# The shift of a batch norm moves from VectorE to an accumulation in PSUM on TensorE

### What does this kernel compute?

```python
x = layernorm(x + attention(x, adj, adj, Wq, Wk, Wv, Wo))
# second layer
top1 = argmax(x.mean(axis=1) @ router_w + router_b)
out = adj @ (x @ expert_w[top1])
...                                   # mean, var per expert and feature
y = (out - mean[top1]) * rsqrt(var[top1] + 1e-5) * gamma[top1] + beta[top1]
return layernorm(x + relu(y))
```

### What does the change do?

The shift row of each expert is now cut into two parts that TensorE can multiply in its fp32r type: ScalarE writes the rounded row (high part) into all partitions, and VectorE overwrites partitions 32 to 63 with the remainder (low part). A matrix `pick` with ones in rows 0 and 32 adds one partition of each. For every tile TensorE multiplies the scaled tile by the identity in f32 and accumulates pick times the row on it, in one of four PSUM banks. VectorE's z operation reads the sum from PSUM, and the separate shift operation and VectorE's two expert loads per pair are gone.

```diff
--- before.py
+++ after.py
@@ -847,6 +847,8 @@
     N = E * C
     RING = 8
     QUADS = RING // UNROLL
+    SUMS = 4
+    LOW = slice(32, 64)
     with ExitStack() as ctx:
         def sb(name, shape, dt=F32):
             return ctx.enter_context(nc.sbuf_tensor(name, shape, dt))
@@ -863,7 +865,8 @@
         half_n, half_u = sb("half_n", [P, N]), sb("half_u", [P, UNROLL])
         mul_col, m_mul, add_col = sb("mul_col", [P, N]), sb("m_mul", [P, N]), sb("add_col", [P, N])
         diag = sb("diag", [P, 2, N, P])
-        mul_row, add_row = sb("mul_row", [P, E, D]), sb("add_row", [P, E, D])
+        mul_row, add_row = sb("mul_row", [P, E, D]), sb("add_row", [P, E, D], F32R)
+        pick = sb("pick", [P, P], F32R)
         y = sb("n_y", [P, RING, D])
         x1 = sb("n_x1", [P, RING, D])
         z = sb("n_z", [P, RING, D])
@@ -875,6 +878,7 @@
         rstd, nb = sb("n_rstd", [P, 2, UNROLL]), sb("n_nb", [P, 2, UNROLL])
         ps_cols = ctx.enter_context(nc.psum_tensor("ps_cols", [P, 2, N], F32))
         ps_count = ctx.enter_context(nc.psum_tensor("ps_count", [P, E], F32))
+        ps_z = [ctx.enter_context(nc.psum_tensor(f"ps_z{i}", [P, D], F32)) for i in range(SUMS)]
         ps_rows = [ctx.enter_context(nc.psum_tensor(f"ps_rows{i}", [P, D], F32)) for i in range(2)]
 
         gb_in, cols_ps, step, inv_done = sem("gb_in"), sem("cols_ps"), sem("bn_step"), sem("bn_inv_done")
@@ -883,7 +887,8 @@
         y_in = [sem(f"n_y_in{i}") for i in range(RING)]
         x1_in = [sem(f"n_x1_in{i}") for i in range(RING)]
         stored = [sem(f"stored{i}") for i in range(RING)]
-        scaled_done, shifted_done, z_done = sem("scaled_done"), sem("shifted_done"), sem("z_done")
+        scaled_done, sum_ps, z_done = sem("scaled_done"), sem("n_sum_ps"), sem("z_done")
+        add_hi_done, picks = sem("add_hi_done"), sem("picks")
         stats_done, mv_done, ve_done = sem("n_stats_done"), sem("n_mv_done"), sem("n_ve_done")
         rstd_done, nb_done, out_done = sem("n_rstd_done"), sem("nb_done"), sem("n_out_done")
 
@@ -941,6 +946,20 @@
                         mm = pe.matmul(ps_rows[n % 2][:, c * P:(c + 1) * P], ones[:, :],
                                        diag[:, w, e * C + c, :], start=True, stop=True)
                     mm.then_inc(rows_ps, 1)
+
+            pe.wait_ge(picks, 3)
+            pe.wait_ge(rows_done, 2 * E)
+
+            def body(t, s, i, last):
+                e = pe.value_load(expert_row[0:1, bass.ds(t, 1)], min_val=0, max_val=E - 1)
+                pe.wait_ge(scaled_done, t + 1)
+                pe.wait_ge(z_done, t + RING - SUMS + 1)
+                dst = ps_z[s % SUMS][:, :]
+                pe.matmul(dst, ident[:, :], y[:, s], start=True, stop=False)
+                pe.matmul(dst, pick[:, :], add_row[:, bass.ds(e, 1), :].rearrange("p a n -> p (a n)"),
+                          start=False, stop=True).then_inc(sum_ps, 1)
+
+            for_steps(pe, body)
 
         @block.vector
         def _(dve):
@@ -984,23 +1003,13 @@
                 nc.vector.tensor_tensor(diag[:, w], ident[:, :].unsqueeze(1).to_broadcast([P, N, P]),
                                         col[:, :].unsqueeze(2).to_broadcast([P, N, P]),
                                         ALU.mult).then_inc(diag_done, 1)
-            for w, row in enumerate((mul_row, add_row)):
-                for e in range(E):
-                    n = w * E + e
-                    dve.wait_ge(rows_ps, n + 1)
-                    nc.vector.tensor_copy(row[:, e, :], ps_rows[n % 2][:, :]).then_inc(rows_done, 1)
-            dve.wait_ge(rows_done, 2 * E)
-            def load_expert(t):
-                return dve.value_load(expert_row[0:1, bass.ds(t, 1)], min_val=0, max_val=E - 1)
-
-            def shift(t, s, e):
-                dve.wait_ge(scaled_done, t + 1)
-                nc.vector.tensor_tensor(y[:, s], y[:, s],
-                                        add_row[:, bass.ds(e, 1), :].rearrange("p a n -> p (a n)"),
-                                        ALU.add).then_inc(shifted_done, 1)
-
-            for s in range(2):
-                shift(s, s, load_expert(s))
+            for e in range(E):
+                dve.wait_ge(rows_ps, e + 1)
+                nc.vector.tensor_copy(mul_row[:, e, :], ps_rows[e % 2][:, :]).then_inc(rows_done, 1)
+            for e in range(E):
+                dve.wait_ge(add_hi_done, e + 1)
+                nc.vector.tensor_tensor(add_row[LOW, e, :], ps_rows[e % 2][LOW, :],
+                                        add_row[LOW, e, :].bitcast(F32), ALU.subtract).then_inc(rows_done, 1)
 
             def body(t, s, i, last):
 
@@ -1009,20 +1018,15 @@
                     return
                 pair = ((t - 1, s - 1), (t, s))
                 for n, place in pair:
-                    dve.wait_ge(shifted_done, n + 1)
+                    dve.wait_ge(sum_ps, n + 1)
                     dve.wait_ge(x1_in[place], i * 16 + 16)
                     dve.wait_ge(out_done, n + 1)
-                    nc.vector.scalar_tensor_tensor(out=z[:, place], in0=y[:, place], scalar=0.0,
+                    nc.vector.scalar_tensor_tensor(out=z[:, place], in0=ps_z[place % SUMS][:, :], scalar=0.0,
                                                    in1=x1[:, place], op0=ALU.max,
                                                    op1=ALU.add).then_inc(z_done, 1)
-                more = not last or s + 1 < RING
-                if more:
-                    first = load_expert(t + 1)
                 for n, place in pair:
                     dve.wait_ge(z_done, n + 1 + RING)
                     nc.vector.bn_stats(stats[:, place % UNROLL], z[:, place]).then_inc(stats_done, 1)
-                if more:
-                    second = load_expert(t + 2)
                 if s % UNROLL == UNROLL - 1:
 
 
@@ -1045,9 +1049,6 @@
                     nc.vector.tensor_scalar(nm[:, u, :], m_sum[:, :], -0.5, None, ALU.mult).then_inc(ve_done, 1)
                     dve.wait_ge(mv_done, r * 5 + 5)
                     nc.vector.tensor_tensor(ve[:, u, :], v_eps[:, :], m_diff2[:, :], ALU.add).then_inc(ve_done, 1)
-                if more:
-                    shift(t + 1, (s + 1) % RING, first)
-                    shift(t + 2, (s + 2) % RING, second)
 
             for_steps(dve, body)
 
@@ -1059,6 +1060,11 @@
                 pool.sem_inc(stored[s], 16)
             nc.gpsimd.memset(half_n[:, :], -0.5).then_inc(halves, 1)
             nc.gpsimd.memset(half_u[:, :], -0.5).then_inc(halves, 1)
+            nc.gpsimd.memset(pick[:, :].bitcast(F32), 0.0).then_inc(picks, 1)
+            pool.wait_ge(picks, 1)
+            for row in (0, LOW.start):
+                nc.gpsimd.memset(pick[row:row + 1, :].bitcast(F32), 1.0).then_inc(picks, 1)
+            pool.wait_ge(picks, 3)
             pool.wait_ge(halves, 2)
             pool.wait_ge(step, 9)
             nc.gpsimd.tensor_tensor(inv[:, :], var_eps[:, :], half_n[:, :], ALU.pow).then_inc(inv_done, 1)
@@ -1095,6 +1101,10 @@
 
         @block.scalar
         def _(act):
+            for e in range(E):
+                act.wait_ge(rows_ps, E + e + 1)
+                nc.scalar.activation(add_row[:, e, :], ps_rows[e % 2][:, :], ACT.Copy).then_inc(add_hi_done, 1)
+
             def body(t, s, i, last):
                 u, k = s // UNROLL, s % UNROLL
                 act.wait_ge(nb_done, i * QUADS + u + 1)
```

### What did one profiled run look like?

One profiled execution on the slowest core, in us unless ns is written; L12 is line 12 of the kernel. 1 busy time (PEld: TensorE's weight loads), 2 busy tenths in 40 slices (PEclk: granted clock), 3 DMA queues, 4 the chain that ended last, 5 costly groups with the idle time before them and its releaser, 6 DMA issues. The chain is left out here.

```text
span 3111.7 us, 78411 instructions
## 1 busy us (share of the span) xinstructions
PE 2667.0 (86%) x22402; PEld 2175.6 (70%) x22403; DVE 2372.4 (76%) x9058; ACT 1474.4 (47%) x5257; POOL 1363.7 (44%) x1168
## 2 busy tenths in 40 slices
PE   8999999999999999999999999996999999910000
PEld 7888888888888888888888888884777777710000
DVE  5777777777777777777777777775777777599998
ACT  4555555555555555555555555553222222212222
POOL 2333333433433333333334333332656665567775
PEclk9999999999999999999999999996999999855555
DMA  4111111111111111111111111112343343458776
GB/s 142 48 48 58 51 47 55 51 47 55 51 53 52 48 58 47 51 55 51 47 55 51 48 57 48 57 38 70 124 131 120 123 131 119 135 172 258 252 247 210
DMA packets 169425, 277.29 MB, mean 89 GB/s; under 512 B 19378, under 2 KB 52146, under 8 KB 168882
## 3 DMA queue, kind: packets, MB, share of 16 engines
q1 hardware_dynamic: 150962, 243.36, 25.0%
q10 hardware_dynamic: 18432, 33.56, 2.8%
HBM read 184.57 MB, written 92.27 MB: 89 GB/s over the span
## 5 line engine op out<-in xcount | busy, mean ns | idle before, releaser
L529 POOL TENSOR_TENSOR probs<-probs,row_scale 128x512 f32<-128x512 f32 x512 | 562.6, 1099 | 1294.2 <-DVE row_scale L418 1281.4
L324 ACT ACTIVATE probs<-neg_s,neg_max 128x128 f32<-128x128 f32 x2048 | 792.8, 390 | 82.0 <-DVE neg_max L394 82.0
L394 DVE CUSTOM_DVE_ANT_0 neg_s<-att_bank,neg_bias 128x128 f32<-128x128 f32 x2048 | 442.6, 286 | 139.1 <-PE att_bank L201 139.0
L324 ACT ACTIVATION_READ_ACCUMULATOR probs<-neg_s,neg_max 128x1 f32 x2048 | 385.2, 188 | 0.0
L352 ACT ACTIVATE probs_t<-att_bank 128x512 f32<-128x512 f32 x256 | 153.0, 598 | 459.8 <-PE att_bank L239 459.8
L403 DVE TENSOR_REDUCE abs_max<-neg_s 128x4 f32<-128x512 f32 x512 | 340.3, 665 | 0.0
L178 PE MATMUL att_bank<-xt_hi,att_w_hi 128*128 128x256 f32 x2048 | 329.5, 284 | 11.2 <-DVE att_w_lo L373 11.2
L460 DVE TENSOR_TENSOR o_lo<-att_bank,o_hi 128x512 fp32r<-128x512 f32 x128 | 88.5, 692 | 318.2 <-ACT o_hi L355 318.2
L178 PE MATMUL att_bank<-xt_lo,att_w_hi 128*128 128x256 f32 x2048 | 330.1, 284 | 0.0
L178 PE MATMUL att_bank<-xt_hi,att_w_lo 128*128 128x256 f32 x2048 | 329.9, 284 | 0.0
L178 PEld LDWEIGHTS att_bank<-xt_hi,att_w_hi 128*128 128x128 f32 x2048 | 291.0, 192 | 20.6 <-issue 10.8
(11 more groups left out here) (116 smaller groups left out, 5355.4 us busy)
## 6 DMA issues: line engine op xcount, KB each, us to landing
xt_stage<-in_x_t SPq DMA_DIRECT2D x64, 512.0 KB, 3.6
x_nat<-in_x SPq DMA_DIRECT2D x128, 256.0 KB, 2.6
x_scratch<-x SPq DMA_DIRECT2D x128, 256.0 KB, 2.0
g_x<-x_scratch SPq DMA_DIRECT2D x128, 256.0 KB, 2.8
n_x<-x_scratch SPq DMA_DIRECT2D x128, 256.0 KB, 3.5
out_x<-n_out ACTq DMA_DIRECT2D x128, 256.0 KB, 4.1
y_scratch<-g_out SPq DMA_DIRECT2D x96, 256.0 KB, 2.0
n_y<-y_scratch SPq DMA_DIRECT2D x96, 256.0 KB, 3.3
```

What stands on the lines that cost most here:

```text
L324: nc.scalar.activation(probs[:, h * P:(h + 1) * P], neg_s[:, h * P:(h + 1) * P], ACT.Exp, bias=neg_max[:, h:h + 1], scale=-1.0, accum_out= ...
L394: nc.vector.tensor_tensor_reduce(neg_s[:, h * P:(h + 1) * P], bank[r][:, c * P:(c + 1) * P], neg_bias[:, s % 2], 1.0, BIG, ALU.add, ALU.mi ...
L529: nc.gpsimd.tensor_tensor(part, part, by, ALU.mult).then_inc(probs_done, 1)
```

### What were the times without the change?

| what | value |
|---|---|
| measured time, median of 3 | 3113.16 us (3112.61 to 3113.67) |
| span of the profiled execution | 3111.7 us |
| normalisation loop, first scaled tile to end | 2735.4 to 3111.7 us |
| in 2900 to 3000 us: VectorE busy | 99.45 us |
| GpSimd busy | 71.25 us |
| ScalarE busy | 29.27 us |
| TensorE busy | 0 us, granted clock 0.50 |
| the profiled execution's own time | 3111.7 us |
| bn_stats of one tile (L1023), mean | 677 ns |
| shift of one tile (L998), min / median / max | 673 / 692 / 1752 ns |
| z of one tile (L1015), min / median / max | 679 / 1213 / 1755 ns |

### What was predicted before the run?

The prediction took DMA as the next bound at 9.2 us a quad: 31 quads x (11.63 - 9.2) is 75 us saved, less some 2 us for the first and last tile, giving 3040 us, 8 times in 10 between 3020 and 3078.

### Did it help?

The kernel now needs 3.8% less time.

The changed kernel takes 2995.09 us (2992.50 to 2996.29) against 3113.41 us (3112.61 to 3115.42) of the kernel before in the same rounds. The ratio is 0.9617, 95% interval 0.9604 to 0.9631: 118 us faster.

The account below looks back on a forecast made before the run.

Parts of the forecast that it names:

- VectorE is the bound before, and z falls to 0.7 us: Final loop: VectorE, busy 99.45 of 100 us, sets the pace; z reading PSUM falls to about 0.7 us.
- VectorE then needs 6.2 us a quad: Final loop after the change: VectorE needs 4 x 0.7 + 4 x 0.65 + 0.75, about 6.2 us a quad.
- GpSimd needs 7.5 us: Final loop: GpSimd needs 4 x 1.29 plus 1.44 and 0.32 for factors and about 0.6 of issue, 7.5 us a quad.
- DMA is the next bound, 8.4 to 9.0 us a quad, taken as 9.2: Final loop: 2.9 MB a quad at 330 to 350 GB/s takes 8.4 to 9.0 us, 9.2 with some unevenness.
- the step from there to 9.2 us, for unevenness: Final loop: the DMA time of 8.4 to 9.0 us a quad was taken as 9.2 us with some unevenness.
- TensorE at half clock would make it slower: Final loop: TensorE stays at 0.50 clock, 14.8 us a quad, kernel near 3210 us; held unlikely, slower overall 0.05.
- 1.55 us a tile: TensorE's new work in the final loop: four times 288 ns plus 396 ns, 6.2 us a quad at full clock.

### Why the direction was right and the size wrong

The main cause of the 118 us: VectorE, which was busy 99% of the final loop, lost the four shifts of a quad (four tiles), and z, its relu and sum with x1, stopped taking turns with GpSimd's multiply because one of its two operands now lies in PSUM. A quad fell from 11.47 to 7.69 us. With the shift alone left out of the old kernel it took 8.83 us and the kernel 3030.7 us, against 3114.3: 84 us of the gain. The read from PSUM is the other 35 us: the changed kernel with z put back to SBUF took 3030.1 us, with z at 1047 ns instead of 680 and GpSimd's multiply at 1490 ns instead of 1274.

- *VectorE is the bound before, and z falls to 0.7 us.* Right: z is 680 ns on average, and never over 693. The Trainium skill, page "SBUF — State Buffer", section "SBUF: two separate sides", says that a VectorE operation with two SBUF inputs and a GpSimd operation that reads SBUF hold a shared port pair exclusively, each for its whole length. The trace agrees with taking turns: two z took 3.42 us beside the multiply in the old kernel, 1.27 us in the new one. One z and one multiply in turn took about 1.7 us, a little less than 0.69 and 1.27 us added up, so they still overlap by some 0.25 us.
- *VectorE then needs 6.2 us a quad.* Too low: it was busy 77.14 of 80 us, some 7.4 us a quad. The missing part is in the small statistics operations, two above all. Four elements a partition, both operands in SBUF, they took 0.87 and 1.13 us on average instead of 0.16, as they end only with GpSimd's multiply. This did not change the outcome much, since GpSimd has the longer queue.
- *GpSimd needs 7.5 us.* Near the 7.69 measured, and this is the bound, but the terms hit the sum partly by luck. The two operations for the layer norm's factors (n_rstd and n_nb) were taken at 1.44 and 0.32 us and took 1.01 and 0.20; issue was taken at 0.6 us and took about 0.9; a wait of 0.57 us for the stretched statistics was not in the sum at all. Taking 1.1 us of VectorE's work away, with part of the transfers left out, shortened a quad by only 0.20 us (7.64 to 7.44); halving three of four multiplies shortened it by 0.50 us with all transfers, and by 1.07 us with part of them left out (7.64 to 6.57).
- *DMA is the next bound, 8.4 to 9.0 us a quad, taken as 9.2.* This is the step that failed. I had divided the rate by the busy share (252 GB/s at 0.77, 314 at 0.90) and called 330 to 350 GB/s the most. The share is not in proportion to the rate: 376 GB/s came with 1.03 and 405 GB/s with 1.05. With x1's later loads gone and 242 GB/s the time stayed at 2994.7 us, so DMA at 376 GB/s did not hold the changed kernel. A real limit showed only when the multiply was halved: a steady 405 GB/s, with GpSimd waiting for loads, 7.12 us for the 2.88 MB of a quad. The steps after it were loose as well: 2.9 MB at 330 to 350 GB/s are 8.3 to 8.8 us, and the step from there to 9.2 us, for unevenness, had no measured row behind it. The largest of the engines' own sums, GpSimd's 7.5 us, would have given 3113 - 31 x (11.63 - 7.5) + 2 = 2987 us, 8 us below the measured time. The DMA term added 1.7 us a quad, 53 us in all, and so more than the 45 us by which the forecast missed.
- *TensorE at half clock would make it slower.* It did not happen: the granted clock rose to 0.91 in the loop, where it had been 0.50 with TensorE idle. Its work was also taken too long, 1.55 us a tile: in 2746 to 2750 us, at a clock of 0.98, the tiles follow each other 1.09 us apart. VectorE waited for it 4.0 us in 220. With all of TensorE's work but z reading SBUF the kernel took 3030.1 us, and without any of it and without the shift 3030.7 us. These two differ also in VectorE's expert loads, so the pair alone does not price TensorE's work at nothing.

The Trainium skill, page "HBM Reference", section "Specifications (TRN2)", puts a core that streams alone at about 425 GB/s, well over its share of the pair's bandwidth. The 405 GB/s of the run with half multiplies lies near that. By that figure 2.88 MB would take 6.8 us, an estimate that would have left GpSimd as the bound.

### What carries over to other kernels?

Before naming DMA the next bound, ask what rate was ever shown to be a limit: a busy share under one that was read beside idle stretches cannot be scaled up to a ceiling, and even a share of 1.03 left room here. A run with some transfers taken away settles it. If a VectorE operation with two SBUF inputs runs beside GpSimd work that reads SBUF, count both as one queue; moving one operand to PSUM separates them, and was worth 35 us here beyond the operation saved. A busy share misleads here too: in the changed kernel VectorE was busy 96% of the loop and GpSimd 80%, and yet GpSimd's queue set the pace, as part of VectorE's busy time was standing behind a multiply.

### What did the runs show of the hardware?

- Tiny two-operand VectorE operations are stretched too: v_sum on 128x4 elements took 1.24 us beside a multiply of 1.28 us, against 0.16 us in the kernel before, where no multiply ran beside it.
- GpSimd suffers from the sharing as well. Its factor operation n_rstd took 1.44 us in the kernel before, where VectorE's shift and then z from SBUF ran beside it, and 1.01 us in the changed kernel beside z from PSUM. For the last quad of the kernel before, with VectorE idle, it also took 1.01 us.
- The DMA share passed one, and its relation to the rate was bent: 0.74 at 242 GB/s, 0.77 at 252, 1.03 at 376, 1.05 at 405. The median time from issue to landing of y's loads was 3.2 us at the kernel before's rate, 5.2 us in the changed kernel and 10.1 us at 405 GB/s, the run in which an engine really waited for them. The share hardly moved between the last two. What set the limit apart was the landing time, the steady rate and the wait itself.
